# Group norm of an image in a convolution: channel sums and squares in two ScalarE passes over two PSUM banks, in place of VectorE's statistics

## Chip, cores and metric

The kernel runs on one core of a Trainium2 chip. The metric is device time in microseconds (us) for one execution, the median of several runs.

## What is computed

The input is 8 images of 32x32 pixels with 128 channels in float32. A convolution whose 3x3 weights are made from the pixels comes first, then an attention layer, then a mixture of eight experts. Only the first is touched:

```
def _gn(v, G=32, eps=1e-05):
    g = v.reshape(B_, H_, W_, G, C_ // G)
    m = jnp.mean(g, axis=(1, 2, 4), keepdims=True)
    s = jnp.var(g, axis=(1, 2, 4), keepdims=True)
    return ((g - m) / jnp.sqrt(s + eps)).reshape(v.shape)

x = x + _L0_conv_ref(_gn(x), ...)
# _L0_conv_ref: wgt = (x @ W1 + b1) @ W2 + b2, nine taps for each of 8 groups of 16 channels
#               out = sum over taps of wgt * shifted x
t = t + _L1_attn_ref(_ln_t(t), ...)
t = t + _L1_ffn_ref(_ln_t(t), ...)
```

A group is 4 channels over all 1024 pixels of an image, and each group needs its mean and its variance.

## The kernel before

The convolution is one block, in which each engine runs its own program through the function `step(n, s, has)`. A step works on three images at once: the 18 tap products of image n (two halves of 512 pixels, nine taps each), the norm and the channel reduction of image n+1, and the end of image n-1. It has 18 places, g = 0 to 17, and the order of instructions on every engine is written out by hand by these places; `norm_parts` says at which place each part of the norm of image n+1 stands. `step` runs for n = -1 (the opening, with only a norm), 0, then 1 to 6 in a loop, then 7 and 8.

For one image, in channels by pixels:

- TensorE turns 8 tiles of `stage` into the two banks `xcm` (`turn`, line 353, place 0).
- VectorE takes `bn_stats` of each bank (line 553, place 1) and adds the four channel means that these give (line 559, place 2). TensorE averages over the 4 channels of a group by a 128x128 matmul with one column (`average`, line 361, place 4), into the bank `misc`.
- VectorE copies the group's mean and in four more instructions makes the channel's variance about it (lines 563 to 579, place 5). TensorE averages again (place 6). VectorE copies the group's variance (line 583, place 7), ScalarE takes the root (line 435), VectorE the reciprocal and the shift (lines 588 and 592, place 8).
- ScalarE normalises both halves from `xcm` into `norm` (line 439, places 8 and 10). TensorE reduces the channels into the same banks `xcm` (line 369, places 12 and 13). ScalarE writes the result twice, as `redu_full` and as `redu` (lines 449 and 450), and GpSimd the low part of it (line 478). Then the banks `xcm` are free for the next turn, and the taps of image n+1 can start.

Beside this run the products. At each place g TensorE makes a tap (line 380) in one of two banks `tapb`, for which it waits until VectorE has read the tap two places back; VectorE multiplies it with the shifted `norm` (line 628). At places 1, 6, 7, 10, 15 and 16 TensorE sums finished products (line 340, `sums`), four taps at a time. ScalarE keeps a finished half (line 456), TensorE turns it back (line 350, places 4 and 13), VectorE adds it to the tokens (line 597, places 6 and 15) and takes four statistics of tokens one place later (line 601). ScalarE's copy of x, from `stage` to `tok` (line 431), stands at place 1 and, with the turn, frees `stage` for SyncE's load of the image two on (line 306).

Of the kernel before, what the change touches and what calls it, by code (L numbers as in the profile page):

```python
# [9 lines left out]
ALU = mybir.AluOpType  # L10
ACT = mybir.ActivationFunctionType
AX = mybir.AxisListType
# [113 lines left out]
def conv_attn_moe(nc, x, w_red, b_red, w_tap, b_tap, n1g, n1b, wq, wkv, wproj, bproj,  # L126
# [4 lines left out]
    with ExitStack() as ctx:  # L131
# [3 lines left out]
        def ps(name, shape, scope=ctx):  # L135
            return scope.enter_context(nc.psum_tensor(name, shape, F32))
# [25 lines left out]
        banks = [ps(f"bank{n}", [P, CHUNK]) for n in range(8)]  # L162
# [19 lines left out]
        with ExitStack() as ph:  # L182
# [37 lines left out]
            redu_full = [sb(f"redu_full{h}", [P, CHUNK], scope=ph) for h in range(HALF)]  # L220
# [14 lines left out]
            bnst = sb("bnst", [P, HALF, 6], scope=ph)  # L235
            cstat = sb("cstat", [P, 1], scope=ph)
            gmean = sb("gmean", [P, 1], scope=ph)
            cvar = sb("cvar", [P, 1], scope=ph)
            gvar = sb("gvar", [P, 1], scope=ph)
# [4 lines left out]
                 ("bordered", "x_kept", "x_turned", "cmean", "cvar", "gmean", "gvar", "gsd_set", "gsd", "chain", "gvec", "normed",  # L244
# [5 lines left out]
            CHAIN = 6  # L250
# [29 lines left out]
            dev4 = misc[:, 8:8 + 2 * HALF].rearrange("p (h k) -> p h k", h=HALF)  # L280
            with nc.Block() as block:
# [31 lines left out]
                def _(pe):  # L313
# [11 lines left out]
                    def step(n, s, has):  # L325
# [35 lines left out]
                        def average(of, value, result):  # L361
                            w(pe, of, n + 2)
                            pe.matmul(misc[:, 0:1], cst[:, C_GN:C_GN + P], value[:, :], start=True, stop=True).then_inc(S[result], 1)

                        def reduce(h):
                            w(pe, "normed", HALF * (n + 2))
                            if opening:
# [4 lines left out]
                        norm_parts = {0: turn, 4: lambda: average("cmean", cstat, "gmean"),  # L372
                                      6: lambda: average("cvar", cvar, "gvar"),
# [31 lines left out]
                def _(act):  # L405
# [19 lines left out]
                    def step(n, s, has):  # L425
# [6 lines left out]

                        def deviation():
                            w(act, "gsd_set", n + 2)
                            act.activation(gsd[:, :], gvar[:, :], ACT.Sqrt, bias=eps5[:, 0:1]).then_inc(S["gsd"], 1)
# [22 lines left out]
                        norm_parts = {1: keep_x, 6: deviation, 8: lambda: normalise(0), 10: lambda: normalise(1),  # L458
# [30 lines left out]
                def _(dve):  # L489
# [50 lines left out]
                    def step(n, s, has):  # L540
                        opening = isinstance(n, int) and n == -1

                        def link(ins):

                            ins.then_inc(S["chain"], 1)

                        def linked(k):
                            w(dve, "chain", CHAIN * (n + 1) + k)

                        def stats():  # L550
                            w(dve, "x_turned", n + 2)
                            for h in range(HALF):
                                ins = dve.bn_stats(bnst[:, h, :], xcm[h][:, :])
                            link(ins)


                        def channel_means():
                            linked(1)
                            dve.tensor_reduce(cstat[:, :], bnst[:, :, 1::3], AX.XY, ALU.add).then_inc(S["cmean"], 1)

                        def group_mean():
                            w(dve, "gmean", n + 2)
                            link(dve.tensor_scalar(gmean[:, :], misc[:, 0:1], 0.25, None, ALU.mult))

                        def deviations():
                            linked(2)
                            link(dve.tensor_scalar(dev4, bnst[:, :, 1::3], gmean[:, 0:1], None, ALU.subtract))

                        def squares():
                            linked(3)  # L570
                            link(dve.scalar_tensor_tensor(dev4, bnst[:, :, 1::3], gmean[:, 0:1], dev4, ALU.subtract, ALU.mult))

                        def variances():
                            linked(4)
                            link(dve.scalar_tensor_tensor(dev4, bnst[:, :, 2::3], 2.0 * HALF / PIX, dev4, ALU.mult, ALU.add))

                        def channel_variances():
                            linked(5)
                            dve.tensor_reduce(cvar[:, :], dev4, AX.XY, ALU.add).then_inc(S["cvar"], 1)

                        def group_variance():
                            w(dve, "gvar", n + 2)
                            dve.tensor_scalar(gvar[:, :], misc[:, 0:1], 0.25, None, ALU.mult).then_inc(S["gsd_set"], 1)

                        def scale():
                            w(dve, "gsd", n + 2)
                            w(dve, "normed", HALF * (n + 1))
                            link(dve.reciprocal(grstd[:, :], gsd[:, :]))

                        def shift():  # L590
                            linked(6)
                            dve.tensor_scalar(gshift[:, :], gmean[:, :], grstd[:, 0:1], -1.0, ALU.mult, ALU.mult).then_inc(S["gvec"], 1)
# [6 lines left out]
                        def t0_stats(n, h, j):  # L599
# [4 lines left out]
                        norm_parts = {1: [stats], 2: [channel_means], 5: [group_mean, deviations, squares, variances, channel_variances],  # L604
                                      7: [group_variance], 8: [scale, shift]}
# [1571 lines left out]
```

## Time and profile before

| | |
|---|---|
| median of 3 runs | 884.35 us (883.49 to 886.73) |
| the profiled execution | 886.53 us, span 884.7 us |
| busy share of the span | TensorE 86%, VectorE 69%, ScalarE 51%, GpSimd 54% |
| mean granted TensorE clock | 0.94 of full speed |
| tap products, line 628 | 144 of 686 ns, 95.2 us |
| statistics of the banks, line 553 | 16 of 687 ns, 10.3 us |
| copy of x, line 431 | 8 of 1043 ns, 8.3 us |

The profile shows one execution. Busy shares are means over stages with different limits. A row of the order of time gives the start and the length in us, the engine, the line, the operation, what it writes and reads, and in brackets how long the engine was idle before it and what ended that. Rows merged under one start (x3) have run one behind the other; on VectorE two rows may overlap by 0.08 us or so, since the next instruction starts before the last one's end is recorded. So the distance between starts is what an instruction costs in a line of them.

### The profile page before, as it was taken

The numbers are of one execution on the slowest core, as the hardware profiler recorded it, in microseconds if no ns is written. First come the engines' busy times: TensorE is split into PE (matmuls) and PEld (weight loads), VectorE is DVE, ScalarE is ACT, GpSimd is POOL, SyncE is SP. The second block draws the span as 40 slices with busy tenths as digits, with TensorE's granted clock in tenths as the row PEclk, the third lists the DMA queues.
The fourth block names the chain that finished last, engine by engine and source line by source line (L and its number), as shares of the span: only waits on it lengthen the run. The fifth ranks groups of instructions, "written<-read, shape, count | busy, mean of one in ns | idle before, by whom it ended". The sixth has DMA issues, their size and how long they took to land. (4 is left out here: it accounts for less than half of the span.)

```text
span 884.7 us, 20334 instructions
## 1 busy us (share of the span) xinstructions
PE 760.0 (86%) x5338; PEld 646.4 (73%) x5338; DVE 608.9 (69%) x2010; ACT 454.2 (51%) x1271; POOL 480.6 (54%) x561
## 2 busy tenths in 40 slices
PE   4888898647888888979999997299999999999990
PEld 3333343237888888868898996199999999999980
DVE  5699989776567777774776775366666656688881
ACT  4232342036756666636666564155555555566661
POOL 1111111034678787883178887457777764466662
PEclk9799999978899999989999997599999999999995
DMA  6010000040000000002011111143333332355644
GB/s 183 25 49 24 24 0 0 1 126 1 2 1 1 1 1 2 1 1 65 2 36 46 43 49 52 47 109 99 86 87 88 84 84 67 107 148 170 187 138 124
DMA packets 60041, 52.24 MB, mean 59 GB/s; under 512 B 9548, under 2 KB 53284, under 8 KB 59940
## 3 DMA queue, kind: packets, MB, share of 16 engines
q1 hardware_dynamic: 49856, 32.96, 14.2%
q0 software_dynamic: 8448, 17.45, 5.9%
q8 instruction: 48, 0.79, 0.4%
q10 hardware_dynamic: 1636, 0.60, 0.2%
q14 instruction: 53, 0.43, 0.2%
HBM read 28.29 MB, written 22.69 MB: 58 GB/s over the span
## 5 line engine op out<-in xcount | busy, mean ns | idle before, releaser
L1937 POOL DMA_INDIRECT mixed<-yt,sidx x136 | 131.2, 965 | 87.4 <-ACT yt L2074 55.2
L2016 PE MATMUL bank<-w2T,hmt 128*128 (+1 forms) x816 | 113.6, 275 | 0.0
L628 DVE TENSOR_TENSOR res<-bank,norm 128x512 f32<-128x512 f32 x144 | 95.2, 686 | 19.3 <-PE bank L380 17.6
L2016 PEld LDWEIGHTS bank<-w2T,hmt 128*128 128x128 f32 (+1 forms) x816 | 101.7, 191 | 0.3
L2095 DVE TENSOR_TENSOR hm<-bank,sl 128x342 f32<-128x342 f32 x136 | 69.8, 514 | 39.9 <-ACT sl L2041 35.2
L478 POOL TENSOR_TENSOR redu<-redu_full,redu 32x512 fp32r<-32x512 f32 x16 | 20.2, 1277 | 130.9 <-ACT redu L450 130.9
L2089 DVE TENSOR_TENSOR xl<-bank,xh 128x128 fp32r<-128x128 f32 x136 | 39.5, 290 | 58.2 <-ACT xh L2036 57.1
L380 PEld LDWEIGHTS bank<-redu,w_taps 128*128 128x128 f32 x144 | 25.1, 192 | 73.2 <-DVE res L628 44.9
L380 PE MATMUL bank<-redu,w_taps 128*128 128x512 f32 x144 | 63.5, 480 | 15.3 <-DVE res L628 13.8
L1304 POOL DMA_INDIRECT xs<-hx,didx x64 | 63.1, 986 | 15.8 <-issue 15.3
L2041 ACT ACTIVATE sl<-bank 128x342 f32<-128x342 f32 x136 | 62.2, 457 | 16.3 <-PE bank L1998 3.6
L2007 PE MATMUL bank<-cst,hm 128*128 128x128 f32 (+1 forms) x408 | 67.1, 273 | 1.1 <-issue 0.6
L2074 ACT ACTIVATE yt<-bank 128x128 f32<-128x128 f32 x136 | 37.8, 278 | 54.3 <-PE bank L2016 52.7
L1481 PE MATMUL bank<-downT,mgv 128*128 128x128 f32 x512 | 60.9, 277 | 0.8 <-DVE tok L1761 0.8
L1071 POOL TENSOR_SCALAR sm<-sm,linv 128x192 f32<-128x192 f32 x64 | 48.9, 782 | 21.3 <-DVE linv L1199 21.3
L2046 ACT ACTIVATE hmt<-bank 85x128 f32<-85x128 f32 x136 | 37.1, 273 | 44.8 <-PE bank L2007 44.7
L1481 PEld LDWEIGHTS bank<-downT,mgv 128*128 128x128 f32 x512 | 58.5, 192 | 1.1 <-DVE tok L1761 1.0
L2007 PEld LDWEIGHTS bank<-cst,hm 128*128 128x128 f32 (+1 forms) x408 | 54.6, 145 | 4.4 <-issue 1.9
L2100 DVE COPY hmt<-bank 128x256 f32<-128x256 f32 x136 | 56.4, 415 | 0.6 <-PE bank L2007 0.6
L1996 PE MATMUL bank<-w1H,xh 128*128 x136 | 55.6, 408 | 0.3
L340 PE MATMUL bank<-res 128*32 128x512 f32 x384 | 52.9, 624 | 0.8 <-DVE res L628 0.8
L1620 POOL TENSOR_SCALAR mht<-res,sc_c,sc_d 128x128 f32<-128x128 f32 x64 | 28.6, 458 | 40.6 <-PE bank L1472 23.1
(307 smaller groups left out, 2145.2 us busy)
## 6 DMA issues: line engine op xcount, KB each, us to landing
xg<-xs SPq DMA_DIRECT2D x136, 65.0 KB
res<-mixed SPq DMA_DIRECT2D x16, 512.0 KB, 4.5
stage<-in_x SPq DMA_DIRECT2D x8, 512.0 KB, 4.1
out<-tok SPq DMA_DIRECT2D x14, 256.0 KB
mixed<-yt,sidx POOLq DMA_INDIRECT x136
res<-in_L_ffn_w SPq DMA_DIRECT2D x1, 1364.0 KB, 6.5
raw<-in_L_ffn_w SPq DMA_DIRECT2D x8, 128.0 KB
w2T<-in_L_ffn_w SPq DMA_DIRECT2D x8, 128.0 KB
```

Source lines behind the costliest of these rows:

```text
L340: ins = pe.matmul(convb[h][rows, :], sel[:, t, rows], prod[t], start=(r == 0), stop=(r == NR - 1), skip_group_check=True)
L380: pe.matmul(tapb[g % TB][:, :], w_taps[:, t * P:(t + 1) * P], redu[s][g // TAPS][:, :], start=True, stop=True).then_inc(S["taps"], 1)
L628: dve.tensor_tensor(prod[t].rearrange("p (h w) -> p h w", w=SIDE), tapb[g % TB][:, :].rearrange("p (h w) -> p h w", w=SIDE), norm[s][:, 16 ...
L1304: pool.indirect_dma_start(xs, bass.IndirectOffsetOnAxis(didx[b][:, j, k:k + 1], 0), hx[b][:, j, :], None).then_inc(dispatched[b % ND], 16)
L1481: ins = pe.matmul(downb[:, c], gv[n % 2][:, k, c], downT[:, k, :], start=(k == 0), stop=(k == UPS - 1))
L1937: pool.indirect_dma_start(mixed, bass.IndirectOffsetOnAxis(sidx[n % RY][:, :], 0), yt[n % RY][:, :], None).then_inc(scattered[n % RS], 16)
L1996: pe.matmul(o, xh[r][:, :], wh[:, a], start=True, stop=False)
L2007: ins = pe.transpose(o, hm[n % 2][:, a:a + m], ident)
L2016: ins = pe.matmul(yb[n % 2][:, 0:P], hmt[n % 2][0:m, k, :], w2T[0:m, c], start=(k == 0), stop=(k == len(HT) - 1))
L2041: act.activation(sl[n % 2][:, :], h1b[n % 2][:, 0:HIDP], ACT.Silu).then_inc(S["silu"], 1)
L2095: dve.tensor_tensor(hm[n % 2][:, :], h3b[n % 2][:, 0:HIDP], sl[n % 2][:, :], ALU.mult).then_inc(S["h_ready"], 1)
L2100: dve.tensor_copy(hmt[n % 2][:, 0:2, :], hb[:, 0:2 * P].rearrange("p (k c) -> p k c", c=P)).then_inc(S["ht_ready"], 1)
```

## The change

VectorE's statistics go, with the five small instructions that make the variance of them. Two of the eight PSUM banks are allocated as one tensor, `pair`, so that one ScalarE instruction can read both. Its first pass (Copy, scale 1/1024) leaves each channel's mean in `xmean`; TensorE averages it at place 3 and VectorE keeps the result, negated and divided by 32, in `gmean`. The second pass (Square, scale 1/32, bias `gmean`) leaves the channel's mean square about the group's mean in `xsquare`; TensorE averages it into a second column of `misc`, and ScalarE takes the root from there. What the passes write beside their sums goes into `redu_full`, which isn't in use at that time. The copy of x moves from place 1 to place 7, behind the root, and the reciprocal moves from place 8 to place 7.

```diff
-        banks = [ps(f"bank{n}", [P, CHUNK]) for n in range(8)]
+        pair = ps("bank01", [P, 2 * CHUNK])
+        banks = [pair[:, 0:CHUNK], pair[:, CHUNK:2 * CHUNK]] + [ps(f"bank{n}", [P, CHUNK]) for n in range(2, 8)]
...
-            redu_full = [sb(f"redu_full{h}", [P, CHUNK], scope=ph) for h in range(HALF)]
+            redu_both = sb("redu_full", [P, HALF * CHUNK], scope=ph)
+            redu_full = [redu_both[:, h * CHUNK:(h + 1) * CHUNK] for h in range(HALF)]
...
-                        def average(of, value, result):
+                        def average(of, value, result, at):
                             w(pe, of, n + 2)
-                            pe.matmul(misc[:, 0:1], cst[:, C_GN:C_GN + P], value[:, :], start=True, stop=True).then_inc(S[result], 1)
+                            pe.matmul(misc[:, at:at + 1], cst[:, C_GN:C_GN + P], value[:, :], start=True, stop=True).then_inc(S[result], 1)
...
-                        norm_parts = {0: turn, 4: lambda: average("cmean", cstat, "gmean"),
-                                      6: lambda: average("cvar", cvar, "gvar"),
+                        norm_parts = {0: turn, 3: lambda: average("xmean", xmean, "gmean", 0),
+                                      6: lambda: average("xsquare", xsquare, "gvar", 1),
                                       12: lambda: reduce(0), 13: lambda: reduce(1)}
...
+                        def mean():
+                            w(act, "x_turned", n + 2)
+                            act.activation(redu_both[:, :], pair[:, :], ACT.Copy, scale=1.0 / PIX, accum_out=xmean[:, :]).then_inc(S["xmean"], 1)
+
+                        def square():
+                            w(act, "gmean_kept", n + 2)
+                            act.activation(redu_both[:, :], pair[:, :], ACT.Square, bias=gmean[:, 0:1], scale=1.0 / ROOT,
+                                           accum_out=xsquare[:, :]).then_inc(S["xsquare"], 1)
+
                         def deviation():
-                            w(act, "gsd_set", n + 2)
-                            act.activation(gsd[:, :], gvar[:, :], ACT.Sqrt, bias=eps5[:, 0:1]).then_inc(S["gsd"], 1)
+                            w(act, "gvar", n + 2)
+                            act.activation(gsd[:, :], misc[:, 1:2], ACT.Sqrt, bias=eps5[:, 0:1]).then_inc(S["gsd"], 1)
...
-                        norm_parts = {1: keep_x, 6: deviation, 8: lambda: normalise(0), 10: lambda: normalise(1),
+                        norm_parts = {1: mean, 4: square, 6: deviation, 7: keep_x, 8: lambda: normalise(0), 10: lambda: normalise(1),
                                       12: lambda: reduced_high(0), 14: lambda: reduced_high(1)}
...
                         def group_mean():
                             w(dve, "gmean", n + 2)
-                            link(dve.tensor_scalar(gmean[:, :], misc[:, 0:1], 0.25, None, ALU.mult))
+                            dve.tensor_scalar(gmean[:, :], misc[:, 0:1], -1.0 / ROOT, None, ALU.mult).then_inc(S["gmean_kept"], 1)
...
                         def scale():
                             w(dve, "gsd", n + 2)
                             w(dve, "normed", HALF * (n + 1))
-                            link(dve.reciprocal(grstd[:, :], gsd[:, :]))
+                            dve.reciprocal(grstd[:, :], gsd[:, :]).then_inc(S["grstd"], 1)
 
                         def shift():
-                            linked(6)
-                            dve.tensor_scalar(gshift[:, :], gmean[:, :], grstd[:, 0:1], -1.0, ALU.mult, ALU.mult).then_inc(S["gvec"], 1)
+                            w(dve, "grstd", n + 2)
+                            dve.tensor_scalar(gshift[:, :], gmean[:, :], grstd[:, 0:1], ROOT, ALU.mult, ALU.mult).then_inc(S["gvec"], 1)
...
-                        norm_parts = {1: [stats], 2: [channel_means], 5: [group_mean, deviations, squares, variances, channel_variances],
-                                      7: [group_variance], 8: [scale, shift]}
+                        norm_parts = {3: [group_mean], 7: [scale], 8: [shift]}
```

VectorE's functions `stats`, `channel_means`, `deviations`, `squares`, `variances`, `channel_variances` and `group_variance` are deleted.

## Rows read from the trace of the kernel before

**Rows 1.** The page's first part: busy us, share of span, instructions.

```profile
PE 760.0 (86%) x5338; PEld 646.4 (73%) x5338; DVE 608.9 (69%) x2010; ACT 454.2 (51%) x1271; POOL 480.6 (54%) x561
```

**Rows 2.** Busy time by stretch: length, engines' busy us, granted clock, DMA share, GB/s.

```profile
30.00:32.00 2.00, 2.00 (x13) 0.48 (x9) 0.08 (x1) 0.24 (x1) 0.00 (x0) 0.50 0.00 0
...
58.60:77.07 18.47, 16.55 (x91) 6.92 (x90) 16.57 (x39) 6.32 (x12) 2.53 (x3) 1.00 0.10 30
```

**Rows 3.** VectorE in order of time, one steady image.

```profile
58.61 0.69 DVE L628 TENSOR_TENSOR res<-bank,norm 128x512 f32<-128x512 f32 x1 [0.93 <-PE bank L380]
...
62.98 1.29 DVE L553 BATCH_NORM_STATS2 bnst<-bank 128x6 f32<-128x512 f32 x2
64.18 0.67 DVE L628 TENSOR_TENSOR res<-bank,norm 128x512 f32<-128x512 f32 x1
64.77 0.15 DVE L559 TENSOR_REDUCE cstat<-bnst 128x1 f32<-128x4 f32 x1
64.83 1.96 DVE L628 TENSOR_TENSOR res<-bank,norm 128x512 f32<-128x512 f32 x3
66.71 0.15 DVE L563 TENSOR_SCALAR gmean<-bank 128x1 f32<-128x1 f32 x1
...
67.81 0.69 DVE L628 TENSOR_TENSOR res<-bank,norm 128x512 f32<-128x512 f32 x1
...
70.30 0.86 DVE L601 BATCH_NORM_STATS2 bst<-tok  x4
71.08 0.14 DVE L588 RECIPROCAL grstd<-gsd 128x1 f32<-128x1 f32 x1
...
71.42 2.06 DVE L628 TENSOR_TENSOR res<-bank,norm 128x512 f32<-128x512 f32 x3
...
77.07 0.69 DVE L628 TENSOR_TENSOR res<-bank,norm 128x512 f32<-128x512 f32 x1 [0.93 <-PE bank L380]
```

**Rows 4.** TensorE's matmuls in order of time, the same image.

```profile
61.63 1.04 PE L358 MATMUL bank<-cst,stage 128*128 128x128 f32 x8
...
64.00 0.50 PE L380 MATMUL bank<-redu,w_taps 128*128 128x512 f32 x1
...
67.83 0.38 PE L363 MATMUL bank<-cvar,cst 128*128 128x1 f32 x2 [0.49 <-DVE cvar L579]
68.15 1.06 PE L340 MATMUL bank<-res 128*32 128x512 f32 x8
...
72.16 0.50 PE L380 MATMUL bank<-redu,w_taps 128*128 128x512 f32 x1 [0.86 <-DVE res L628]
```

**Rows 5.** ScalarE in order of time: the copy of x, a pass with a sum.

```profile
59.09 1.04 ACT L431 ACTIVATE tok<-stage 128x1024 f32 x1
...
199.38 0.66 ACT L976 ACTIVATE ek<-bank,nkmax 128x512 f32<-128x512 f32 x1
199.95 0.18 ACT L976 ACTIVATION_READ_ACCUMULATOR ek<-bank,nkmax 128x1 f32 x1
```

**Rows 6.** Groups by line: the table load, x count, busy us and mean ns.

```profile
L413 ACT ACT_TABLE_LOAD x1 | 1.3, 1283 | 4.6 <-issue 4.6
```

**Rows 7.** Opening and image 0 in order of time, VectorE, ScalarE and TensorE.

```profile
9.17 1.29 DVE L553 BATCH_NORM_STATS2 bnst<-bank 128x6 f32<-128x512 f32 x2
...
11.33 0.16 DVE L563 TENSOR_SCALAR gmean<-bank 128x1 f32<-128x1 f32 x1 [0.68 <-PE bank L363]
...
14.06 1.45 ACT L439 ACTIVATE norm<-bank,gshift,grstd 128x512 f32<-128x512 f32 x2 [0.48 <-DVE gshift L592]
...
5.67 1.94 PE L358 MATMUL bank<-cst,stage 128*128 128x128 f32 x8 [5.67 <-DMA stage<-in_x]
...
25.80 0.47 PE L380 MATMUL bank<-redu,w_taps 128*128 128x512 f32 x1 [1.22 <-DVE res L628]
...
29.22 1.93 PE L340 MATMUL bank<-res 128*32 128x512 f32 x8
...
35.34 0.47 PE L380 MATMUL bank<-redu,w_taps 128*128 128x512 f32 x1 [0.45 <-DVE res L628]
```

More of the change, by code:

```diff
@@ L234, in conv_attn_moe @@
             prod = [res[:, at + t * CT:at + (t + 1) * CT, :].rearrange("p j c -> p (j c)") for t in range(TAPS)]
-            bnst = sb("bnst", [P, HALF, 6], scope=ph)
-            cstat = sb("cstat", [P, 1], scope=ph)
+            xmean = sb("xmean", [P, 1], scope=ph)
+            xsquare = sb("xsquare", [P, 1], scope=ph)
             gmean = sb("gmean", [P, 1], scope=ph)
-            cvar = sb("cvar", [P, 1], scope=ph)
-            gvar = sb("gvar", [P, 1], scope=ph)
             gsd = sb("gsd", [P, 1], scope=ph)
@@ L243, in conv_attn_moe @@
             S = {name: sem("c_" + name, ph) for name in
-                 ("bordered", "x_kept", "x_turned", "cmean", "cvar", "gmean", "gvar", "gsd_set", "gsd", "chain", "gvec", "normed",
+                 ("bordered", "x_kept", "x_turned", "xmean", "xsquare", "gmean", "gmean_kept", "gvar", "gsd", "grstd", "gvec", "normed",
                   "reduced", "redu_high", "redu_ready", "taps", "products", "rounds",
@@ L249, in conv_attn_moe @@
             T0_AT = (15, 6)
-            CHAIN = 6
+            ROOT = PIX ** 0.5
             def w(eng, name, count):
@@ L279, in conv_attn_moe @@
             wvw_out = tapb[1][:, 0:P]
-            dev4 = misc[:, 8:8 + 2 * HALF].rearrange("p (h k) -> p h k", h=HALF)
             with nc.Block() as block:
@@ L541, in step @@
                         opening = isinstance(n, int) and n == -1
[L543 to L559, printed above, removed]
                         def group_mean():
                             w(dve, "gmean", n + 2)
-                            link(dve.tensor_scalar(gmean[:, :], misc[:, 0:1], 0.25, None, ALU.mult))
[L565 to L583, printed above, removed]
+                            dve.tensor_scalar(gmean[:, :], misc[:, 0:1], -1.0 / ROOT, None, ALU.mult).then_inc(S["gmean_kept"], 1)
                         def scale():
```

## Prediction, written before the changed kernel ran

> **What bounds the kernel now.** I read the page's busy line first: TensorE is busy 86% of the span, VectorE 69%, ScalarE 51% [rows 1]. These shares are means over the whole kernel, and the change touches only the convolution, the kernel's first stage. So I next read one steady image in the busy times by stretch: in 18.47 us TensorE is busy 16.55, VectorE 16.57, ScalarE 6.32, at a granted clock of 1.00 [rows 2]. Neither of the first two has room, and ScalarE is idle two thirds of the time. Last I read the order of time of VectorE [rows 3] and TensorE [rows 4], because both run in program order and hand work to each other: a tap's matmul waits for the product two back, and the product waits for its tap.
>
> The image's period is the distance of the two like rows, both idle 0.93 before product 14: 77.07 - 58.61 = 18.46 us [rows 3]. In it VectorE's line runs nearly unbroken from the statistics at 62.98 to the end of product 10 at 73.5, with both statistics between products 0 and 1, the channel mean before product 2, five small instructions before product 5, and two before product 8. TensorE waits for that line: its second half's group average starts only at 67.83, 0.49 late, behind the channel variance, and tap 10 starts at 72.16, 0.86 late, behind product 8 [rows 4]. So in this stretch VectorE is what ends last, and every 0.1 us taken from its line between product 1 and product 8 pulls tap 10 forward, until TensorE's own order binds. From tap 10 to the next image's turn TensorE's waits are not behind the statistics, and I take that part as it is.
>
> **What is removed from VectorE, in each image.** The two statistics push product 1 from 62.98 to 64.18: 1.20 us. The channel mean pushes by 0.06 (64.77 to 64.83). The five small ones at step 5 take 66.71 to 67.81 = 1.10; one of them stays (the group mean, now at step 3), and as it has no successor waiting on VectorE it costs the pitch of 0.06, so 1.04 goes. The copy of the group variance goes: another 0.06. Reciprocal and shift took 71.08 to 71.42 = 0.34, as the second waits for the first; with a product between them they cost two pitches, 0.12, so 0.22 goes. Sum 1.20 + 0.06 + 1.04 + 0.06 + 0.22 = 2.58 us of 18.46 [rows 3]. That isn't the gain: I have to see what is late next.
>
> **What is added to ScalarE.** Two passes of 128x1024. The nearest row for the first (Copy) is the copy of x, also 128x1024, 1040 ns. A pass with a sum in this kernel shows as an ACTIVATE and a READ_ACCUMULATOR, the second starting 0.57 after a first of 0.66 and ending 0.09 after it [rows 5]. So the mean takes about 1.04 + 0.09 = 1.13, and the square, with a bias from a tile, about 1.2 (the exponential of 512 with such a bias takes 0.66, more than half of the copy's 1.04). Bounds: 1.1 and 1.1 below, twice the copy, 2.1 and 2.2, above, if a pass over two banks ran at half rate; I take the low end, since its row has the same count of elements. The Trainium skill ("ScalarE: Activation LUTs", What ACT_TABLE_LOAD costs) gives 186 ns plus 0.833 ns for each element, and 93 ns for each pointer operand: by it 1.04 and 1.13 us before the read-out, which is the same sum. Its rules for kernel authors there also speak against the change: additions and products belong on VectorE, which it calls faster by element. The trace agrees on the rates (1.20 us for the statistics, 2.3 for the two passes), but the rule weighs engines alone, and here one has 12 us to spare.
>
> **One steady image, walked again.** Times as in rows 3 to 5, the turn at 61.63 kept.
> - The turn ends at 62.67 and ScalarE's mean runs to 63.86. ScalarE is free, as the copy of x (59.1 to 60.1 before) now comes at step 7. keep_conv of the last image follows behind the mean, when the sums ahead of tap 2 are done, as before.
> - Product 1 now waits for its tap only and starts at about 63.14 (tap 1 at 62.61, and 0.53 from a tap's start to its product). Product 2 waits for tap 2 at 64.00, behind the sums: 64.53. Here VectorE idles 0.8: part of the 2.58 is lost to a wait on TensorE.
> - Tap 3 at about 64.3, then TensorE's average of the means at 64.6, for which the mean (63.86) is early by 0.7. Its result is there at 64.9; VectorE's group mean follows product 2 at 65.13, product 3 at 65.20, product 4 at 65.80. Nothing behind the group mean waits longer.
> - ScalarE's square runs 65.35 to 66.55. Tap 6 waits for product 4 (0.71 from a product's start to the tap that it frees): 66.51. The average of the squares follows 0.34 later, 66.85, instead of 67.83. The square is early by only 0.25, so this is the tight place: tap 7 and all sums are queued behind this average on TensorE, and product 7 on VectorE behind them.
> - Sums 0.32 later at 67.17 (68.15 before), tap 7 at 68.16, product 7 at 68.69. The deviation reads PSUM itself and is done by 67.6; the reciprocal at 68.3 costs nothing, since VectorE waits for tap 7 there. The copy of x, 67.6 to 68.6, lies in ScalarE's idle time ahead of the shift; it frees the next load later, 6 us behind its turn, of a buffer used a whole image on.
> - Four statistics of tokens from 69.29 (0.78, from 70.30 to 71.08 [rows 3]), shift, product 8 at 70.15 for 71.42 before. Tap 10 at 70.89 for 72.16. Normalisation starts 1.2 us earlier also, and the rest of the image follows TensorE.
>
> The gain is 72.16 - 70.89 = 1.27 us for each image, a period of 17.2. Half of 2.58 goes into VectorE's new wait for tap 2 and into taps 6 and 7. Six images run so (the statistics appear in eight steps, two of which are the opening and image 0): 7.6 us.
>
> **Opening and image 0** [rows 7]. In the opening VectorE is busy with the tap weights until 9.17, though the first turn is done at 7.61. ScalarE's mean can run at once to 8.85; the hop over TensorE costs 0.68 as it does before 11.33; group mean 0.15, square to 11.0, hop 0.68, deviation 0.3, to 12.0. Now the copy of x stands in the way: 12.0 to 12.95, and normalisation starts at 12.9 for 14.06. Gain 1.2, of which I see 0.8 to 1.4. In image 0 the granted clock is 0.50 for a time [rows 2]. The turn takes 1.9 us, then VectorE's statistics hold back TensorE by 1.22 (row at 25.80), and the sums start at 29.22. Walked as above, relative to its turn, they start about 1.6 earlier. From there to tap 10 at 35.34 TensorE's own work at the slow clock sets the pace (product 8 waits for tap 8 behind two sums, and tap 10 waits 0.45 for it), so that stays. Gain 1.6, between 0.8 and 3.7; the upper end has the slow clock gone, as the same work takes 6.1 us here and 4.0 in a steady image (68.15 to 72.16).
>
> **Sum:** 7.6 + 1.2 + 1.6 = 10.4 us. The profiled execution has 886.53 us around a span of 884.7, 2.2 above the median of 884.35; later stages shift as a whole, as the norm scales behind the convolution wait for its end. So 886.5 becomes 876.1, and the median 874.0.
>
> **Rivals.**
> - *The passes are long.* If a pass over both banks took twice its time, mean 2.1 and square 2.2, the average of the means would be 0.4 late and that of the squares 1.2 late. Of the 1.27 nothing is left, the opening loses 0.9 and image 0 gains 0.2: 884 to 885. For it: the 0.25 of slack, and no row reads two banks in one instruction. Against it: the row of 1040 ns for as many elements. It is the way in which the rule of the Trainium skill ("ScalarE: Activation LUTs", Rules for kernel authors) that keeps such sums on VectorE would come true here.
> - *Square isn't with Sqrt in the loaded table.* Then two loads of 1283 ns [rows 6] come into each image, ahead of square and deviation: the reciprocal comes at 69.95 for 68.3, product 8 1.35 later; per image +0.1, opening +1.4, image 0 -0.3: 886. The same page of the Trainium skill (Table sets) has such switches cost 2.7 us with the drain; by it two switches would cost 2.8 more in each of eight chains, and the kernel would come to an estimate of 908. Against it: the diff adds no load, and ScalarE now goes between Copy, Identity and Sqrt in each image with no load between.
> - *Slower: TensorE's clock.* In image 0 the clock fell to 0.50 behind a stretch with a wait of 1.22 us. If the square held up its average by over a microsecond in steady images, and the clock fell there, the stretch from the sums to tap 10 would take 6.1 for 4.0: 2.1 more in each of six images, on top of the long passes: 897. It decides from a square of about 2.3 us on. Against it: by the walk TensorE's longest wait shrinks from 0.86 to some 0.5.
> - *More than forecast:* the clock doesn't fall in image 0, and tap 2's wait is shorter: 869.
>
> **Chances.** Forecast (870 to 879.5) 0.78; more gain 0.07; long passes 0.06; table loads 0.03; slower through the clock 0.06. The range of 869.5 to 880 takes in the bounds of opening and image 0 and 0.3 us an image of error in the walk. A difference of 0.5%, 4.4 us, is about what a measurement tells from no change. Faster 0.85, same 0.09, slower 0.06.
>
> **What would show it.** Period 17.2 for 18.46; in each image a VectorE wait of 0.8 before product 2, and 0.3 before product 7; mean 1.04 and square 1.12 plus reads of 0.19, the second ending 0.2 to 0.3 ahead of its average; the last of the convolution some 10 us earlier. Wrong if the idle time of TensorE's average of the squares is put down to ScalarE, if loads of tables appear between, or if image 0 moves by other than 1 to 3 us.

## The result, and the profile after

| | before | changed |
|---|---|---|
| median, us | 884.88 (6 runs, 883.49 to 886.73) | 875.46 (6 runs, 872.85 to 877.96) |
| ratio, 95% interval | | 0.9892, 0.9871 to 0.9913 |
| the profiled execution, us | 886.53, span 884.7 | 875.45, span 873.6 |

The change makes the kernel 9.4 us faster; 874.0 was forecast. On another chip the same two kernels gave 884.87 and 877.60 (run e10 below), a ratio of 0.9912 (0.9895 to 0.993), 7.3 us; the two intervals overlap. What follows shows that the forecast was right for the steady images, wrong in the opening, and that image 0 moved by more than the forecast allowed, through TensorE's clock.

The page's first part, of the changed kernel [rows 1]:

```profile
PE 754.4 (86%) x5338; PEld 647.0 (74%) x5338; DVE 593.4 (68%) x1946; ACT 471.7 (54%) x1303; POOL 479.0 (55%) x561
```

VectorE has lost 15.5 us of work in all and the span 11.1. ScalarE has gained 17.5 us of work.

One steady image, by stretch (length, TensorE, weight loads, VectorE, ScalarE, GpSimd, granted clock, DMA), of the changed kernel [rows 2]:

```profile
56.35:73.51 17.16, 15.99 (x91) 7.03 (x90) 14.51 (x33) 8.56 (x14) 2.52 (x2) 1.00 0.11 32
```

TensorE is busy 15.99 of 17.16 us, VectorE 14.51. VectorE was level with TensorE before and now has 2.6 us of room; TensorE has 1.2. The image starts at the turn at 56.35 as the one before did at 61.63, so 5.28 is taken off the times of the prediction to compare them.

VectorE in order of time, changed kernel (line 597 is the tap product, 567 the addition to the tokens) [rows 3]:

```profile
56.50 2.11 DVE L597 TENSOR_TENSOR res<-bank,norm 128x512 f32<-128x512 f32 x3
59.25 0.69 DVE L597 TENSOR_TENSOR res<-bank,norm 128x512 f32<-128x512 f32 x1 [0.64 <-PE bank L379]
59.86 0.15 DVE L553 TENSOR_SCALAR gmean<-bank 128x1 f32<-128x1 f32 x1
59.93 2.06 DVE L597 TENSOR_TENSOR res<-bank,norm 128x512 f32<-128x512 f32 x3
...
62.50 0.68 DVE L597 TENSOR_TENSOR res<-bank,norm 128x512 f32<-128x512 f32 x1
63.10 0.15 DVE L558 RECIPROCAL grstd<-gsd 128x1 f32<-128x1 f32 x1
63.36 0.69 DVE L597 TENSOR_TENSOR res<-bank,norm 128x512 f32<-128x512 f32 x1
63.96 0.86 DVE L571 BATCH_NORM_STATS2 bst<-tok  x4
64.75 0.20 DVE L562 TENSOR_SCALAR gshift<-gmean,grstd 128x1 f32<-128x1 f32 x1
64.86 2.05 DVE L597 TENSOR_TENSOR res<-bank,norm 128x512 f32<-128x512 f32 x3
```

The wait of 0.64 before product 2 at 59.25 is the new one. Of the small instructions only three are left, each in a gap of 0.07 to 0.26.

TensorE in order of time, changed kernel (357 turn, 379 tap, 339 sums, 362 averages, 349 turn back) [rows 4]:

```profile
56.35 1.04 PE L357 MATMUL bank<-cst,stage 128*128 128x128 f32 x8
57.32 0.47 PE L379 MATMUL bank<-redu,w_taps 128*128 128x512 f32 x1
57.72 1.06 PE L339 MATMUL bank<-res 128*32 128x512 f32 x8
58.72 0.73 PE L379 MATMUL bank<-redu,w_taps 128*128 128x512 f32 x2
59.28 0.28 PE L362 MATMUL bank<-xmean,cst 128*128 128x1 f32 x2
60.00 0.50 PE L379 MATMUL bank<-redu,w_taps 128*128 128x512 f32 x1 [0.44 <-DVE res L597]
60.34 0.60 PE L349 MATMUL bank<-cst,res 128*128 128x128 f32 x4
60.69 1.09 PE L379 MATMUL bank<-redu,w_taps 128*128 128x512 f32 x2
61.62 0.28 PE L362 MATMUL bank<-xsquare,cst 128*128 128x1 f32 x2
61.83 1.06 PE L339 MATMUL bank<-res 128*32 128x512 f32 x8
62.82 0.50 PE L379 MATMUL bank<-redu,w_taps 128*128 128x512 f32 x1
...
65.60 0.50 PE L379 MATMUL bank<-redu,w_taps 128*128 128x512 f32 x1 [0.62 <-DVE res L597]
...
73.51 1.04 PE L357 MATMUL bank<-cst,stage 128*128 128x128 f32 x8
```

Neither average waits. Tap 2 comes in the pair at 58.72, behind the sums of 57.72, and that is what product 2 waited for. Tap 10, at 65.60, waits 0.62 for product 8 where it waited 0.86.

ScalarE in order of time, changed kernel (434 mean, 438 square, 464 the finished half, 443 root, 430 copy of x, 447 normalisation) [rows 5]:

```profile
57.42 1.03 ACT L434 ACTIVATE redu_full<-bank 128x1024 f32<-128x1024 f32 x1 [3.53 <-PE bank L357]
58.34 0.19 ACT L434 ACTIVATION_READ_ACCUMULATOR redu_full<-bank 128x1 f32 x1
58.86 0.60 ACT L464 ACTIVATE res<-bank 128x512 f32<-128x512 f32 x1 [0.32 <-PE bank L339]
60.04 1.11 ACT L438 ACTIVATE redu_full<-bank,gmean 128x1024 f32<-128x1024 f32 x1 [0.59 <-DVE gmean L553]
61.06 0.19 ACT L438 ACTIVATION_READ_ACCUMULATOR redu_full<-bank,gmean 128x1 f32 x1
61.93 0.26 ACT L443 ACTIVATE gsd<-bank,eps 128x1 f32<-128x1 f32 x1 [0.69 <-PE bank L362]
62.09 1.05 ACT L430 ACTIVATE tok<-stage 128x1024 f32 x1
64.98 1.45 ACT L447 ACTIVATE norm<-bank,gshift,grstd 128x512 f32<-128x512 f32 x2 [1.83 <-DVE gshift L562]
```

A pass of 1024 over two banks takes 1.03 and 1.11 us, and the read of its sum ends 0.08 to 0.1 behind it. The second read ends at 61.25, 0.37 ahead of its average at 61.62. ScalarE had been idle 3.5 us ahead of the mean.

**Where the 11.64 us of the convolution come from.** The first instruction of the norm scales, right behind it, starts at 175.90 before and at 164.26 after. The turns cut this way into pieces (starts of the turns of images 1, 2 and 7 before: 21.80, 43.28, 135.47; after: 21.65, 39.26, 125.11):

| piece | before | after | gain | forecast |
|---|---|---|---|---|
| opening, to the turn of image 1 | 21.80 | 21.65 | 0.15 | 1.2 |
| image 0, turn to turn | 21.48 | 17.61 | 3.87 | 1.6 |
| a steady image, mean of five | 18.44 | 17.17 | 1.27 | 1.27 |
| six of these | | | 7.6 | 7.6 |

The steady images are met; the two pieces ahead of them miss in opposite directions, so that a part of the closeness of the total is luck. Image 0 gained more than the upper bound of 3.7. From the norm scales to the end of the span it is 708.8 us before and 709.3 after; in the other profiles of this study, where nothing in that part is changed either, it is 707.0 to 711.3. That part alone moves a whole time by up to 4 us, and so the runs below are read by their turns. All but e9 and e10 are single executions.

### The profile page after: what moved, and what is told of

Its sections match the earlier page's. It is cut to its first block and busy times, and to the rows that moved or that the text cites. A ratio compares the mean times of both kernels' runs of the same rounds, so it can differ in the third digit from the quotient of the medians.

```text
span 873.6 us, 20266 instructions
## 1 busy us (share of the span) xinstructions
PE 754.4 (86%) x5338; PEld 647.0 (74%) x5338; DVE 593.4 (68%) x1946; ACT 471.7 (54%) x1303; POOL 479.0 (55%) x561
## 5 line engine op out<-in xcount | busy, mean ns | idle before, releaser
L379 PE MATMUL bank<-redu,w_taps 128*128 128x512 f32 x144 | 61.6, 471 | 13.2 <-DVE res L597 11.0
L339 PE MATMUL bank<-res 128*32 128x512 f32 x384 | 51.1, 605 | 0.8 <-DVE res L597 0.8
```

What stands on the lines that cost most here:

```text
L339: ins = pe.matmul(convb[h][rows, :], sel[:, t, rows], prod[t], start=(r == 0), stop=(r == NR - 1), skip_group_check=True)
L379: pe.matmul(tapb[g % TB][:, :], w_taps[:, t * P:(t + 1) * P], redu[s][g // TAPS][:, :], start=True, stop=True).then_inc(S["taps"], 1)
```

## The experiments

Each is an edit of the changed kernel, but for e8 (an edit of the kernel before) and e10 (no edit). "Image 0" is the distance of the turns of images 1 and 2, "period" the mean distance of the turns of images 2 to 7, "first tap" the start of the first tap's matmul (20.43 in the changed kernel, 20.56 before).

**e1: the statistics back on VectorE, in image 0 alone.**

```diff
+            spare6 = sb("spare6", [P, HALF, 6], scope=ph)
...
+                        def held():
+                            w(dve, "x_turned", n + 2)
+                            for h in range(HALF):
+                                dve.bn_stats(spare6[:, h, :], w_taps[:, 0:CHUNK].bitcast(F32))
+
                         norm_parts = {3: [group_mean], 7: [scale], 8: [shift]}
+                        if isinstance(n, int) and n == 0:
+                            norm_parts[1] = [held]
```

> The changed kernel, with two statistics of 128x512 (of the tap weights, result unused) put back on VectorE at place 1 of the step of image 0 alone, behind the first turn. Baseline: turns of images 1 and 2 at 21.65 and 39.26 us, granted clock 1.00 from 25 on. Theory A (VectorE's statistics made TensorE wait 1.2 us and with that the clock fell to 0.50 at 28 us in the kernel before): a wait of TensorE over 1 us before tap 3, the clock falls again behind it, and the turn of image 2 comes 2 to 3.5 us later, at 41.5 to 42.8. Theory B (the clock's course depends on something else, and image 0 gained by its shorter chain alone): clock stays at 1.00 and the turn comes 0.5 to 1.2 later, at 39.8 to 40.5. Steady period 17.17 under both.

Measured: 876.13 us (before 885.29 on that chip), turns at 21.32 and 41.73, image 0 20.41. Most of theory A's numbers came: the turn 2.5 later, a wait of 1.21, and a granted clock of 0.50:

```profile
25.06 0.76 PE L380 MATMUL bank<-redu,w_taps 128*128 128x512 f32 x1 [1.21 <-DVE res L605]
```

But its order of cause is not there. Theory A had the clock fall again behind that wait; in this trace it stands at 0.50 from 22.0 on, 3 us before the wait ends, and doesn't come back until about 32. So the run doesn't show that the statistics make the clock fall, and e10 shows the same course without them.

**e2: the same in every step from image 0 on** (`if not opening:` in place of the condition).

> The changed kernel, with two statistics of 128x512 (of the tap weights, result unused) back on VectorE at place 1 of every step from image 0 on. Steady period now 17.17 us. Theory A (half of VectorE's saving goes into its wait for tap 2 behind the sums): product 1 starts 1.0 later, product 2 only 0.25 later, group mean and all behind it about 0.5 later, period 17.6 to 17.7. Rival (VectorE's busy time sets the period one for one): period 18.3 to 18.4, the 1.2 us in full. Image 0 as in the run with the statistics there alone.

Measured: 879.89 us, period (130.21 - 41.90) / 5 = 17.66. 1.2 us more work on VectorE costs 0.49 us of period. In the trace of this run product 1 and 2 follow each other without a wait and the group mean comes at 81.09, 3.92 behind its turn (77.17), for 3.51 in the changed kernel (59.86 - 56.35):

```profile
78.51 1.27 DVE L578 BATCH_NORM_STATS2 spare<-w_taps 128x6 f32<-128x512 f32 x2
79.70 1.27 DVE L605 TENSOR_TENSOR res<-bank,norm 128x512 f32<-128x512 f32 x2
81.09 0.16 DVE L554 TENSOR_SCALAR gmean<-bank 128x1 f32<-128x1 f32 x1
```

So the statistics and the wait for tap 2 fill the same time. VectorE's work is worth less than half its length here, as the walk had it.

**e3: each of ScalarE's passes made twice.**

```diff
+            spare = sb("spare", [P, HALF * CHUNK], scope=ph)
...
+            spareb = sb("spareb", [P, HALF * CHUNK], scope=ph)
...
                         def mean():
                             w(act, "x_turned", n + 2)
+                            act.activation(spareb[:, 0:1024], pair[:, 0:1024], ACT.Copy)
...
                         def square():
                             w(act, "gmean_kept", n + 2)
+                            act.activation(spare[:, 0:1024], pair[:, 0:1024], ACT.Copy)
```

> The changed kernel, with a plain copy of the 128x1024 of both banks into an unused tile ahead of the mean and another ahead of the square, so that each pass takes about 0.93 us more. Theory (the average of the means has 0.7 us of slack, that of the squares 0.35, and tap 7 is queued behind the latter): the first average 0.2 late, the second 0.7 to 0.9 late, period 17.9 to 18.1, nearly all of the gain gone. Rival from the prediction (TensorE then waits over 1 us in each image and its clock falls): granted clock under 1.00 in steady images and period 19 to 20. Rival (both passes are off the path): 17.2.

Measured: 889.46 us, 4.2 more than the kernel before. Turns at 43.68, 61.63, 79.61, 97.55, 116.97, 134.93: four images of 17.94 to 17.98, as the theory has them, and one of 19.42. The expectation's period is met, but not its words "nearly all of the gain gone". The average of the squares now waits for ScalarE in each image, 0.35 or 0.36. In the image of 19.42 the granted clock fell behind it; TensorE in order of time in the image ahead of it and in that one:

```profile
85.55 0.38 PE L364 MATMUL bank<-xsquare,cst 128*128 128x1 f32 x2 [0.35 <-ACT redu_full L442]
85.86 1.07 PE L341 MATMUL bank<-res 128*32 128x512 f32 x8
...
103.49 0.38 PE L364 MATMUL bank<-xsquare,cst 128*128 128x1 f32 x2 [0.35 <-ACT redu_full L442]
103.81 1.93 PE L341 MATMUL bank<-res 128*32 128x512 f32 x8
```

The same sums take 1.07 and 1.93 us behind the same wait. The stretch of 105 to 107 us has a granted clock of 0.50, where TensorE runs at 1.2 GHz and not at 2.4:

```profile
105.00:107.00 2.00, 2.00 (x9) 0.49 (x9) 0.50 (x1) 0.12 (x1) 0.00 (x0) 0.50 0.20 39
```

The rival of the long passes is a real mechanism, smaller than it was priced: passes twice as long cost 0.79 of the 1.27 in a steady image. The rival of the clock is borne out in part: the clock fell in the image of 19.42, at a cost of 1.46, and again in the last of the six (its sums at 141.18 take 1.87), not by 2.1 in each. As the same wait stood in the other four, the wait alone doesn't decide it. The convolution's end is at 176.35, 12.1 later than in the changed kernel: 0.6 in the opening, 3.8 in image 0 (21.42, with the clock at 0.50 as well), and 7.7 in the six images.

**e4: the load of n2b_row moved forward.**

```diff
                     load_x(0)
+                    sp.dma_start(n2b_row[:, :], n2b.rearrange("(a c) -> a c", a=1).to_broadcast([P, P])).then_inc(loaded, 16)
...
-                    sp.dma_start(n2b_row[:, :], n2b.rearrange("(a c) -> a c", a=1).to_broadcast([P, P])).then_inc(loaded, 16)
                     load_x(1)
```

> The changed kernel, with SyncE's load of n2b_row moved from behind the other weights to right behind the first load of x. Baseline: TensorE's turns of the weights start at 12.83, the first tap at 20.43. Theory A (in the opening the shorter norm is hidden by this one late load): the weights are turned from about 11.4 on, as soon as the average of the squares is done, and the first tap comes 1.0 to 1.4 earlier, at 19.0 to 19.4. Rival B (another load of the same group lands as late, or the broadcast takes bandwidth from the rest): less than 0.4 earlier.

Measured: 872.38 us, first tap 18.44, 2.0 earlier and more than theory A gave. TensorE in the opening, in the changed kernel and then in e4 (362 averages, 317 turns of the weights, 368 reduction of the channels):

```profile
10.82 0.59 PE L362 MATMUL bank<-xsquare,cst 128*128 128x1 f32 x2 [1.49 <-ACT redu_full L438]
12.83 0.90 PE L317 MATMUL bank<-cst,rawq 128*128 128x128 f32 x3 [1.42 <-DMA n2b_row<-in_L_attn_norm_b]
...
15.57 3.06 PE L368 MATMUL bank<-norm,w_redT 128*96 128x512 f32 x4
```

```profile
10.91 0.58 PE L362 MATMUL bank<-xsquare,cst 128*128 128x1 f32 x2 [1.49 <-ACT redu_full L438]
11.36 0.88 PE L317 MATMUL bank<-cst,rawq 128*128 128x128 f32 x3
...
14.14 2.33 PE L368 MATMUL bank<-norm,w_redT 128*96 128x512 f32 x4
```

The average of the squares at 10.82 for 12.46 is the shorter chain; the 1.42 behind it is the weights' load, of which this one transfer lands last. With it gone the turns of the weights come 1.47 earlier and the reduction 1.43. The rest of the 2.0 isn't shown to be the load's: the reduction took 3.06 and takes 2.33, but the same four matmuls take 3.73 in e10, the changed kernel itself. Image 0 takes 16.53 here, with the clock at 1.00 all through.

**e5: the square 0.3 us later** (a copy of 128x256 of the banks ahead of it, otherwise as in e3).

> The changed kernel, with a plain copy of 128x256 into an unused tile ahead of the square, about 0.3 us. Theory (the square's sum ends 0.3 us before TensorE comes to the average of the squares): average in its place or 0.05 late, period 17.15 to 17.25 us as without it (17.17). Rival (the square is already what ends last): period 17.4 to 17.5.

Measured: 877.6 us (before 886.6 on this chip), period (126.78 - 40.67) / 5 = 17.22. 0.28 of delay costs 0.05: the slack is there. In this trace the read of the square's sum ends at 80.23 and its average starts at 80.33 without a wait; e3, where the square comes later still, has the wait.

**e6: the copy of x ahead of the mean**, at place 1 as before.

```diff
-                        norm_parts = {1: mean, 4: square, 6: deviation, 7: keep_x, 8: lambda: normalise(0), 10: lambda: normalise(1),
+                        norm_parts = {1: lambda: (keep_x(), mean()), 4: square, 6: deviation, 8: lambda: normalise(0), 10: lambda: normalise(1),
```

> The changed kernel, with ScalarE's copy of x back at place 1, ahead of the mean, instead of place 7. Theory (before the turn ScalarE is idle for 3.5 us, and ahead of normalisation it is idle as well): period 17.17 under both orders; in the opening normalisation starts 0.9 earlier but the first tap doesn't move by more than 0.2. Rival (the move was needed, since the copy would hold up the mean): mean 1 us later, period 17.4 or more.

Measured: 874.86 us, period 17.17, image 0 17.60; first tap 19.93, earlier by 0.5 and not by at most 0.2. The turns of the weights start 0.49 earlier (12.34 for 12.83), as the load of n2b_row landed earlier; e10 has this (12.30, first tap 19.89) without the edit. Normalisation starts at 12.45 for 12.54, not 0.9 earlier. In the steady images this part of the change is worth nothing either way. ScalarE's copy ends at 71.5 in this run, 2.6 us before the mean can start:

```profile
70.47 1.04 ACT L430 ACTIVATE tok<-stage 128x1024 f32 x1
74.14 1.02 ACT L434 ACTIVATE redu_full<-bank 128x1024 f32<-128x1024 f32 x1 [2.63 <-PE bank L357]
```

**e7: TensorE's sums cut in halves.**

```diff
+            AT0, AT1, AT2 = (5, 6, 7, 8, 9, 10), (14, 15, 16, 17), (1, 2)
...
-                        def sums(n, h, r):
+                        def sums(n, h, r, part):
 
-                            last = max(SEQ.index(t) for _, t in ROUNDS[r])
+                            todo = ROUNDS[r][2 * part:2 * part + 2]
+                            last = max(SEQ.index(t) for _, t in todo)
...
-                            for q, t in ROUNDS[r]:
+                            for q, t in todo:
...
-                            ins.then_inc(S["rounds"], 1)
+                            if part:
+                                ins.then_inc(S["rounds"], 1)
...
-                                if g in (6, 7, 10):
-                                    sums(n, 0, (6, 7, 10).index(g))
-                                if g in (15, 16):
-                                    sums(n, 1, (15, 16).index(g))
-                            if g == 1 and has(-1):
-                                sums(n - 1, 1, 2)
+                                if g in AT0:
+                                    sums(n, 0, *divmod(AT0.index(g), 2))
+                                if g in AT1:
+                                    sums(n, 1, *divmod(AT1.index(g), 2))
+                            if g in AT2 and has(-1):
+                                sums(n - 1, 1, 2, AT2.index(g))
```

> The changed kernel, with each of TensorE's six sums of four taps per image cut into two of two taps at neighbouring places (5 to 10, 14 to 17, and 1 and 2 of the next step), so that VectorE waits for 0.5 us of sums between two taps and not for 1.0. Theory (VectorE's waits of 0.64 before products 2, 11 and so on come from TensorE's sums between two taps with only two tap banks): period 16.2 to 16.9 us for 17.17. Rival (TensorE's own work of 15.5 and the change between kinds of matmul, some 0.15 for each of six more, bound it): 17.0 to 17.6.

Measured: 917.08 us, period (159.28 - 46.40) / 5 = 22.58. Neither expectation. The halves take as long as the whole: in the changed kernel a sum of four taps, eight records, takes 1.06 (57.72 above), here one of two taps, four records, takes 1.05, and TensorE is busy without a gap:

```profile
92.74 1.05 PE L341 MATMUL bank<-res 128*32 128x512 f32 x4
...
91.54:114.12 22.58, 22.58 (x92) 7.89 (x91) 15.20 (x31) 8.63 (x14) 2.50 (x2) 1.00 0.08 23
```

The four taps of a sum go to four column quarters of 32 each. Two of them cost the time of four, so the quarters run side by side, and TensorE's busy time rises from 15.99 to 22.58, 1.1 for each of the six cuts. The Trainium skill ("TensorEngine Tiling (Array Packing)", Available Configurations) lists four tiles for 128 rows and 32 columns. The times of 1.05 and 1.06 here agree with it. VectorE's waits behind the sums stay unproved by this run, since it added work instead of spreading it.

**e8: the kernel before, with n2b_row loaded first** (the edit of e4).

> The kernel before, with SyncE's load of n2b_row moved to right behind the first load of x, as in e4. Theory (in the kernel before, the norm's chain of the opening ended last, at 12.96, with the load done at about 12.8; only in the changed kernel is the load what ends last): turns of the weights at 12.8 to 13.0 and first tap at 20.4 to 20.6 as before, period 18.44. Rival (the load order helps the opening by itself): first tap 1 us or more earlier here too.

Measured: 884.99 us, turns of the weights at 13.06, first tap 20.49, period 18.45. No wait stands before the turns of the weights. The theory holds: the load is on the path only once the norm's chain is shorter. (Image 0 takes 21.72 here, 21.48 in the kernel before.)

**e9: e4 and e6 together**, as a version to keep.

> The changed kernel with both: n2b_row loaded right behind the first x, and ScalarE's copy of x ahead of the mean. In e4 ScalarE ended last in the opening (copy 11.69, normalisation 12.64, weights to 15.54, then the first reduced half at 15.64). Theory: with the copy out of that line the first tap comes 0.5 to 0.9 earlier than the 18.44 of e4, at 17.5 to 18.0, image 0 keeps a granted clock of 1.00, period 17.17; in time 3.5 to 5 us less than the changed kernel on the same chip. Rival (something else, GpSimd's low part or the weights on VectorE, takes over at once): first tap within 0.2 of 18.44 and 2.5 to 3.5 us less.

Measured: 876.04 us (6 runs, 873.44 to 878.88), ratio to before 0.9901 (0.9878 to 0.9924). First tap 18.49, so the rival is right on the first tap. Normalisation starts at 12.26 for 12.64 in e4, but TensorE comes to the reduction at 14.06 only, behind its turns of the weights (the first row is ScalarE's, the second TensorE's):

```profile
12.26 1.45 ACT L447 ACTIVATE norm<-bank,gshift,grstd 128x512 f32<-128x512 f32 x2 [0.48 <-DVE gshift L562]
...
14.06 2.46 PE L368 MATMUL bank<-norm,w_redT 128*96 128x512 f32 x4
```

In time it is 1.6 below e10 by the medians, less than the 2.5 to 5 expected, and the two kernels' runs overlap. The convolution ends at 161.21, 3.05 before the changed kernel's first profile, but its rest took 710.9 for 709.3.

**e10: the changed kernel again.**

> The changed kernel itself, as the measure for e9 on the same chip: ratio to the kernel before 0.987 to 0.991, as in its first timing (0.9892); in the trace turns of image 1 and 2 about 17.6 apart and a period of 17.17. If the fall of the clock in image 0 is a matter of chance from one execution to the next, image 0 may take 20 us here.

Measured: 877.60 us (6 runs, 875.12 to 878.69), ratio 0.9912 (0.9895 to 0.993). Turns at 21.54, 41.52 and 127.36: period 17.17, but image 0 takes 19.98 us, with the same code that took 17.61. The same stretch in the changed kernel's first profile, then in this one:

```profile
28.00:30.00 2.00, 2.00 (x18) 0.39 (x10) 1.10 (x4) 0.93 (x2) 0.00 (x0) 1.00 0.00 1
```

```profile
28.00:30.00 2.00, 2.00 (x9) 0.29 (x1) 0.33 (x2) 0.99 (x2) 0.00 (x0) 0.50 0.00 0
```

Half the clock, half the matmuls. The course of the clock tells more than one stretch does. In the kernel before, in the changed kernel's first profile, in e1 and in this run, in this order:

```profile
25.00:28.00 3.00, 1.71 (x6) 1.04 (x6) 2.96 (x8) 0.00 (x0) 0.00 (x0) 1.00 0.54 163
25.00:28.00 3.00, 2.41 (x15) 1.37 (x16) 2.77 (x6) 1.57 (x4) 0.00 (x0) 1.00 0.00 0
25.00:28.00 3.00, 2.64 (x6) 1.78 (x7) 2.08 (x5) 1.21 (x2) 0.00 (x0) 0.50 0.00 0
25.00:28.00 3.00, 2.69 (x12) 1.67 (x14) 2.39 (x5) 1.42 (x4) 0.00 (x0) 0.50 0.00 0
```

In all four the clock falls around the turn of image 1, between 21.2 and 22.2. In the first two it is back at 1.00 before 25, and the kernel before then falls a second time, from 28.2 to 35. In e1 and e10 it stays at 0.50 until about 32. No statistic stands on VectorE's line in e10, so a long stretch at 0.50 doesn't need them, and two executions of one kernel differ in it. Whether the second fall of the kernel before hung on its wait of 1.22 isn't shown: no run separates that. Mean granted clock from 20 to 36 us, and image 0 (e7, with other work on TensorE, left out):

| run | statistics in image 0 | clock | image 0, us |
|---|---|---|---|
| before; e8 | yes | 0.68; 0.57 | 21.48; 21.72 |
| e1; e2 | yes (put back) | 0.68; 0.68 | 20.41; 20.41 |
| e3 | no, passes doubled | 0.68 | 21.42 |
| e10; e5 | no | 0.68; 0.79 | 19.98; 19.14 |
| changed; e6 | no | 0.89; 0.89 | 17.61; 17.60 |
| e4; e9 | no, weights turned earlier | 1.00; 1.00 | 16.53; 16.53 |

Before and e10 both have TensorE at 0.50 for about 10 us of image 0, though in different stretches, and 1.50 us lie between them; from e8 to e10 it is 1.74. An estimate of what the change itself brings in image 0 is thus 1.5 to 1.7. From e10 to e1, which have the same course, it is 0.43, near the 0.49 of e2 in steady images. By this estimate the other 2.4 us of the first comparison (19.98 for 17.61, one kernel) are the clock.

## Why the prediction was right, and where not

**Steady images: right in mechanism and size.** With 5.28 taken off, the walk had product 2 at 59.25 (measured 59.25), the average of the means at 59.3 (59.28), the group mean at 59.85 (59.86), the square's end at 61.27 (61.25), the average of the squares at 61.57 (61.62), product 7 at 63.41 (63.36), product 8 at 64.87 (64.86) and tap 10 at 65.61 (65.60). That removed VectorE work counts for only half is shown by e2 (0.49 for 1.2), and the slack of the averages by e5 (0.05 for 0.28) and e3 (0.79 for twice 0.93). Small sizes were off without a cost to the sum: VectorE's wait before product 2 was 0.64 and not 0.8 (the walk's own starts, 63.14 and 64.53, leave 0.7 behind a product of 0.69), product 7 started 0.18 behind the end of product 6 and not 0.3, and the square's read was 0.37 early and not 0.25.

**The cost of the passes: right.** 1.03 and 1.11 were measured for 1.04 and 1.12, and the read of the sum adds 0.1 or less. That a pass reads two banks costs nothing that these rows show. By the figures of the Trainium skill ("ScalarE: Activation LUTs", What ACT_TABLE_LOAD costs) the estimates for these forms are 1.04 and 1.13; the trace agrees, with 1.03 and 1.11. The rule of the Trainium skill on the same page (Rules for kernel authors) that additions and products belong on VectorE did not decide here: the two passes take longer (2.3 us) than the statistics did (1.2), on an engine that had been idle 3.5 us at that place. No load of a table appears between square and root, so the rival of the tables is out.

**The opening: wrong.** The step that failed is "In the opening ... Gain 1.2, of which I see 0.8 to 1.4". The shorter chain is there: its second average starts at 10.82 for 12.46, and normalisation at 12.54 for 14.06. But TensorE's reduction stands behind the turns of the weights, and the prediction never asked when their loads land. They wait for twelve loads, and that of n2b_row is late: 1.42 us of wait, a gain of 0.15 in all. In e1, e2 and e10, with the same opening, the gain is 0.26 to 0.48, still under the bound of 0.8. e4 takes the wait away and gets the gain, and e8 shows that the load was hidden before. It could have been asked of the rows: the turns of the weights started at 12.96 directly behind the average, so nothing told that their loads were done long before.

**Image 0: outside its bounds in the first comparison.** The prediction gave 1.6, between 0.8 and 3.7, and named a move by other than 1 to 3 us as a sign of being wrong. Measured were 3.87, so that sign was met. Against e10 it is 1.50. What was mis-sized is the clock: the prediction priced its slow stretch at 6.1 for 4.0, 2.1 us, and the two profiles of the changed kernel differ by 2.37. It also tied the fall to the wait of 1.22 us; e10 has a long stretch at 0.50 without the statistics, and e1 has its fall ahead of their wait, so the tie is not shown. That the 1.6 came so near the 1.50 is in part luck, since the clock took another course in e10 than in the kernel before.

**Sum.** 7.6 + 0.15 + 1.5 = 9.3 us by the pieces with the long slow stretch in both, and 11.6 in the first comparison. The convolution's end in e10 is 166.49, 9.4 before the kernel before. The medians are 9.4 and 7.3 below the kernel before, against the 10.4 forecast. How many of the executions behind them had an image 0 of 17.6 or of 20 isn't known, since only two of them have a profile; with a later part that varies by up to 4 us between profiles the medians can't settle the pieces.

**Left open:** what makes the clock fall in image 0 in one execution and not in the next. Only where the weights were turned 1.47 us earlier (e4, e9) did it stay at 1.00, in two of two profiles, which is too few to call it cured. Whether VectorE's waits behind the sums could be spread without more work on TensorE wasn't tried.

## What to carry to other kernels

Take an engine's work off where two in-order engines feed each other through two buffers, and walk one period again instead of subtracting: here 2.58 us less work on VectorE gave 1.27 us, since the partner's own order took over at two places. For a stretch that runs once, ask of each instruction behind the shortened chain what else it waits for, loads above all; a wait that was covered before has no row in the profile. And before a difference in clock is put down to an edit, look at when the clock fell and at a second profile of the same kernel: e1 came near most of its theory's numbers, but its clock fell before the wait that was to cause it, and e10 did the same without the edit.

## What the runs showed of the hardware that wasn't expected

- Matmuls of 128 rows by 32 columns into different column quarters run side by side: two taps (four records) in 1.05 us, four taps (eight records) in 1.06, at 512 elements each.
- TensorE's granted clock can fall behind a wait of 0.35 us in one image and not behind the same wait in the images around it (e3: sums of 1.93 us and 1.07 us). Two executions of one program differ by 2.4 us in one image, with a mean granted clock of 0.89 and 0.68 around it.
- In two executions of the changed kernel the turns of the weights, both waiting for the load of n2b_row (64 KB), started 0.53 us apart (12.83 and 12.30), as much as e6 moved the first tap.
